# Expert stage as two passes of 39 tiles, with scatters in place of gathers, in a decoder of two layers

**Trace summary.** The page is one execution under the profiler, slowest core; times in us unless marked ns, Lnnn a source line. Parts: engine busy times, 40 slices in busy tenths (PEclk is TensorE's granted clock), DMA queues, the critical chain, the costliest instruction groups (busy, mean ns, idle before and its releaser), DMA issues. The chain is left out here.

```text
span 2732.5 us, 49486 instructions
## 1 busy us (share of the span) xinstructions
PE 2354.2 (86%) x16048; PEld 1842.8 (67%) x16048; DVE 1869.3 (68%) x4490; ACT 1643.3 (60%) x3283; POOL 1352.9 (50%) x1313
## 2 busy tenths in 40 slices
PE   5999999669999958999999999986999898599881
PEld 3667676559999835565665656654787777599881
DVE  3888888545656437777777777772777777477783
ACT  3777777545555426776766767663444343388883
POOL 4777777453334255455454545521556565202556
PEclk9999999779999978999999999996999999799996
DMA  2222222152222001111111111113233433355896
GB/s 62 73 67 74 70 71 66 40 168 73 86 65 66 18 29 32 42 39 43 41 41 42 38 42 39 33 39 127 86 117 121 137 124 107 128 160 181 275 279 199
DMA packets 236524, 241.65 MB, mean 88 GB/s; under 512 B 36926, under 2 KB 222528, under 8 KB 236144
## 3 DMA queue, kind: packets, MB, share of 16 engines
q1 hardware_dynamic: 214704, 192.11, 23.0%
q0 software_dynamic: 20480, 46.39, 5.3%
q10 hardware_dynamic: 1088, 0.00, 0.0%
HBM read 132.78 MB, written 101.25 MB: 86 GB/s over the span
## 5 line engine op out<-in xcount | busy, mean ns | idle before, releaser
L1554 DVE TENSOR_REDUCE f_nm<-f_raw 128x4 f32<-128x1024 f32 x256 | 312.8, 1222 | 107.5 <-PE f_raw L1667 104.6
L1390 POOL TENSOR_TENSOR f_hm<-f_hm,f_mhalf 128x64 f32<-128x64 f32 x32 | 366.4, 11449 | 2.7
L1459 ACT ACTIVATE f_PT<-f_sco 128x1024 f32<-128x1024 f32 x256 | 262.2, 1024 | 99.1 <-PE f_sco L1684 98.7
L2399 POOL DMA_INDIRECT d_pick<-expert_out,e_out_slots x128 | 133.2, 1041 | 221.7 <-DMA expert_out<-d_eo 135.7
L916 ACT ACTIVATE b_hT<-b_H,b_b1r 128x512 f32<-128x512 f32 x128 | 88.4, 691 | 162.4 <-PE b_H L1046 147.0
L1684 PE MATMUL f_sco<-f_q4T,f_k4T 64*128 64x256 f32 x1024 | 130.9, 336 | 51.0 <-DMA f_q4T<-f_nmT 36.6
L1925 POOL DMA_INDIRECT expert_in<-g_xm,e_slots x128 | 129.8, 1014 | 40.2 <-issue 37.0
L677 PE MATMUL a_bank<-a_w,a_xnT 128*128 128x512 f32 x256 | 127.1, 621 | 21.9 <-ACT a_xnT L394 21.9
L1061 PE MATMUL b_O<-b_w2l,b_hTh 128*128 128x256 f32 x512 | 145.9, 285 | 0.0
L1061 PE MATMUL b_O<-b_w2h,b_hTh 128*128 128x256 f32 x512 | 144.7, 283 | 0.0
L1061 PE MATMUL b_O<-b_w2h,b_hTl 128*128 128x256 f32 x512 | 143.6, 280 | 0.0
(11 more groups left out here) (368 smaller groups left out, 7722.3 us busy)
## 6 DMA issues: line engine op xcount, KB each, us to landing
e_xs<-expert_in SPq DMA_DIRECT2D x85, 256.0 KB, 3.3
expert_out<-d_eo SPq DMA_DIRECT2D x85, 256.0 KB, 2.5
x_scratch<-a_x SPq DMA_DIRECT2D x64, 256.0 KB, 3.1
b_w<-in_L_ffn_W_dram SPq DMA_DIRECT2D x16, 1024.0 KB, 5.7
a_x<-in_x_dram SPq DMA_DIRECT2D x32, 256.0 KB, 3.8
a_cx<-in_ctx_dram SPq DMA_DIRECT2D x32, 256.0 KB, 3.4
f_x<-x_scratch SPq DMA_DIRECT2D x32, 256.0 KB, 2.7
f_q4T<-f_nmT SPq DMA_DIRECT2D x128, 64.0 KB, 2.3
```

The source lines that it names most:

```text
L1390: g.tensor_tensor(hm[b % 2][:, :], hm[b % 2][:, :], mhalf[:, :], ALU.pow).then_inc(hroot, 1)
L1459: s.activation(PT[n % 3][:, t, :, :], heads(SCO), ACT.Exp, scale=float(DH) ** -0.5).then_inc(probs_ready, 1)
L1554: v.tensor_reduce(nm[:, t, g * HG:(g + 1) * HG], heads(RAW), AX.X, ALU.max, negate=True)\
L2399: g.indirect_dma_start(pick[b % GR][:, t, c, :], None, ex.eo_d[k], bass.IndirectOffsetOnAxis(ap=ex.out_slots[:, b, t, c:c + 1], axis=0), b ...
```

**Timings so far.**

| what | value |
|---|---|
| time, median of 3 | 2748.13 us (2747.97 to 2748.63) |
| span of the profiled execution | 2732.5 us |
| TensorE busy | 2354.2 us, 86% |
| VectorE busy | 1869.3 us, 68% |
| ScalarE busy | 1643.3 us, 60% |
| GpSimd busy | 1352.9 us, 50% |
| DMA, mean over the span | 88 GB/s |
| input tile e_xs, 256 KB, from issue to landing (median) | 3.3 us |
| one gather (128 rows of 1 KB) on GpSimd, mean of 128 | 1.04 us |
| first transpose of the expert stage | at 2369.83 us |

**Reference program.**

```python
x = x + _L1_xattn_ref(_layernorm(x, axis=-1), ctx_1024, ...)      # the cross pass
x = x + _L1_ffn_ref(_layernorm(x, axis=-1), gate_w, gate_b, w1, b1, w2, b2)  # the expert stage

def _L1_ffn_ref(x, gate_w, gate_b, w1, b1, w2, b2):
    scores = xf @ gate_w + gate_b                     # 8192 x 8
    topk_s, topk_i = jax.lax.top_k(scores, 2)
    comb = jnp.zeros_like(scores).at[jnp.arange(n)[:, None], topk_i].add(topk_s)
    h = jnp.maximum(jnp.einsum('nd,edh->neh', xf, w1) + b1, 0.0)
    eo = jnp.einsum('neh,ehd->ned', h, w2) + b2
    out = jnp.einsum('ne,ned->nd', comb, eo)
```

**Change tried.** Each token's row, its normalized row, its two gate values, the slot of the second expert and its own number are packed into one row of 2,176 bytes (2 x 272 numbers) and scattered into the queue of its first expert; the normalized half is scattered into the queue of its second expert (1,088 bytes). The expert stage works through 39 tiles of the first queue, adds the weighted result to the row itself and scatters the sum to the row's place in part_d (the second queue's order); then through 39 tiles of the second queue, whose sums of the first pass are loaded from part_d, and scatters the result into the output. The gathers, the stores of the expert outputs and of the rows x5, and their loads are gone. Every odd tile fetches the low part of its first weights from a copy in DRAM. The rows of the first 17 tiles are laid out in small pieces during the cross pass, the rest after its last batch. There are eight input buffers, and one is loaded again when its scatter has landed.

The diff, cut to its core:

```diff
+        self.NE, self.TILE, self.RAW, self.D = NE, 2 * P, 6, D
+        self.W = D + 16
+        self.OUT_OF_RANGE = 1 << 18
+        self.region = B * S + self.TILE
+        self.spare = NE * self.region
+        self.rows = self.spare + self.TILE
+        self.SNAP = 3 * B // 4
+        self.EARLY = self.SNAP * S // self.TILE - (NE - 1)
+        self.TILES = B * S // self.TILE + NE - 1
+        self.WHOLE = (B * S - NE * (self.TILE - 1) + self.TILE - 1) // self.TILE
+        self.queue_d = [nc.dram_tensor("first_in", (self.rows, 2 * self.W), F32).ap(),
+                        nc.dram_tensor("second_in", (self.rows, self.W), F32).ap()]
+        self.part_d = nc.dram_tensor("first_out", (self.rows, D), F32).ap()
...
+        self.w1l = [sb(f"w1l{n}", [P, 1, C, D], F32R) for n in range(self.WR)]
         self.xs_loaded = [nc.alloc_semaphore(f"e_xs_loaded{n}") for n in range(self.XR)]
...
+    def load_tile(self, sync, m):
+        k = m // self.TILES
+        row = sync.value_load(self.row[0:1, m:m + 1], min_val=0, max_val=self.spare)
+        sync.dma_start(self.xs[m % self.XR][:, :, k:, :], self.queue_d[k][bass.ds(row, self.TILE), :]
+                       .rearrange("(p t) (k w) -> p t k w", p=P, w=self.W)).then_inc(self.xs_loaded[m % self.XR], 16)
+
+    def load_w1l(self, sync, m):
+        e = sync.value_load(self.expert[0:1, m:m + 1], min_val=0, max_val=self.NE - 1)
+        sync.dma_start(self.w1l[m % self.WR][:, :, :, :].bitcast(F32),
+                       self.w1l_d[bass.ds(e, 1), :, :, :].rearrange("e p c d -> p e c d"))\
+            .then_inc(self.w1l_loaded[m % self.WR], 16)
...
 
-            def pad(k):
-                sync.wait_ge(pads_ready, k + 1)
-                for e in range(NE):
-                    row = sync.value_load(pad_row[k][0:1, e:e + 1], min_val=0, max_val=ex.xs_d.shape[0] - ex.TILE)
-                    sync.dma_start(ex.xs_d[bass.ds(row, ex.TILE), :].rearrange("(n p) d -> p n d", p=P),
-                                   zero[:, :].unsqueeze(1).broadcast_to([P, T, D])).then_inc(pads_filed, 16)
+            def store_low(q):
+                sync.wait_ge(expert_w_split, q + 1)
+                sync.dma_start(ex.w1l_d[q, :, :, :], ex.wl[0][:, q, :, :].bitcast(F32)).then_inc(low_stored, 16)
...
-                    pad(ex.block_of(n - 5)[0])
-            sync.wait_ge(table_step, 20)
-            sync.wait_ge(pads_filed, 16 * NE)
-            for r in range(3):
-                sync.wait_ge(filed[r], 64 * len(range(r, ex.BLOCKS[0], 3)))
-            for m in range(ex.XR - 1):
-                ex.load_tile(sync, m, 0, m)
-            pad(NB_ - 1)
+                if 0 <= n - FIRST - 4 < NE:
+                    store_low(n - FIRST - 4)
+            sync.wait_ge(low_stored, 16 * NE)
+            sync.wait_ge(table_step, EARLY_STEPS)
             for r in range(YR):
-                sync.wait_ge(x5_stored[r], 16 * len(range(r, B, YR)))
+                sync.wait_ge(filed[r], 64 * len(range(r, ex.SNAP, YR)))
+            for m in range(ex.AHEAD):
+                ex.load_tile(sync, m)
+                if ex.fetched(m):
+                    ex.load_w1l(sync, m)
             sync.wait_ge(expert_b_in, 32)
-            sync.wait_ge(dummies_zero, 16 * NB_)
-            sync.wait_ge(pads_filed, 16 * NE * NB_)
+            sync.wait_ge(spare_filed, 16 * 3 * T)
...
             def file_rows(b):
                 pool.wait_ge(slot_ready, b + 1)
+                g.iota(meta[b % YR][:, :, 1, :], [[P, T], [0, 1]], base=b * S, channel_multiplier=1).then_inc(tok_ready, 1)
+                pool.wait_ge(tok_ready, b + 1)
                 stand_alone(pool, pool_passed)
                 for t in range(T):
                     for k in range(2):
-                        g.indirect_dma_start(ex.xs_d, bass.IndirectOffsetOnAxis(ap=ex.slots[:, b, t, k:k + 1], axis=0),
-                                             xm[b % 3][:, t, :], None, bounds_check=ex.xs_d.shape[0] - 1,
-                                             oob_is_err=False).then_inc(filed[b % 3], 16)
+                        slot = (first_slot[b % YR][:, t:t + 1], meta[b % YR][:, t, 0, :])[k]
+                        row = pk[b % YR][:, t, k:, :].rearrange("p k w -> p (k w)")
+                        g.indirect_dma_start(ex.queue_d[k], bass.IndirectOffsetOnAxis(ap=slot, axis=0), row, None,
+                                             bounds_check=ex.rows - 1, oob_is_err=False).then_inc(filed[b % YR], 16)
...
-
-            TABLE_STEPS = 20
+                v.scalar_tensor_tensor(first_slot[b % YR][:, :], ixf[:, :, 0], float(ex.region), pos[:, :, 0], ALU.mult, ALU.add)
+                v.scalar_tensor_tensor(meta[b % YR][:, :, 0, 0], ixf[:, :, 1], float(ex.region), pos[:, :, 1], ALU.mult, ALU.add)\
+                    .then_inc(slot_ready, 1)
+
+            tabled = [0]
+
+            def made(ins):
+                ins.then_inc(table_step, 1)
+                tabled[0] += 1
+                dve.wait_ge(table_step, tabled[0])
+
+            def whole_tiles(k):
+                made(v.tensor_scalar(count[:, :], carry[:, k, :], 1.0, None, ALU.add))
+                made(v.tensor_tensor(over[:, :, :], count[:, :].unsqueeze(2).broadcast_to([P, NE, steps]),
+                                     steps256[:, :].unsqueeze(1).broadcast_to([P, NE, steps]), ALU.is_ge))
+                made(v.tensor_reduce(whole[:, :], over[:, :, :], AX.X, ALU.add))
+
+            def sum_up(q):
+                made(v.tensor_tensor(tri_n[:, 0:q, 0:q], tri[:, 0:q, 0:q],
+                                     tiles_of[:, 0:q].unsqueeze(1).broadcast_to([P, q, q]), ALU.mult))
+                made(v.tensor_reduce(cum[:, 1:q + 1], tri_n[:, 0:q, 0:q], AX.X, ALU.add))
+
+            def lay_out_rows(at, n, q):
+                made(v.scalar_tensor_tensor(offset[:, 1:q + 1], cum[:, 0:q], float(-ex.TILE), first_row[:, 0:q], ALU.mult, ALU.add))
+                made(v.tensor_tensor(change[:, 0:q], offset[:, 1:q + 1], offset[:, 0:q], ALU.subtract))
+                made(v.tensor_tensor(past[:, 0:n, 0:q], cum[:, 0:q].unsqueeze(1).broadcast_to([P, n, q]),
+                                     tile_no[:, 0:n].unsqueeze(2).broadcast_to([P, n, q]), ALU.is_le))
+                made(v.tensor_tensor(past_n[:, 0:n, 0:q], past[:, 0:n, 0:q],
+                                     change[:, 0:q].unsqueeze(1).broadcast_to([P, n, q]), ALU.mult))
+                made(v.tensor_reduce(rowf[:, 0:n], past_n[:, 0:n, 0:q], AX.X, ALU.add))
+                made(v.tensor_tensor(rowf[:, 0:n], rowf[:, 0:n], tile_row[:, 0:n], ALU.add))
+                made(v.tensor_scalar(ex.row[:, at:at + n], rowf[:, 0:n], float(ex.spare), None, ALU.min))
+            def lay_out_experts(at, n, q):
+                made(v.tensor_tensor(past_n[:, 0:n, 1:q], past[:, 0:n, 1:q],
+                                     next_expert[:, 1:q].unsqueeze(1).broadcast_to([P, n, q - 1]), ALU.mult))
+                made(v.tensor_reduce(rowf[:, 0:n], past_n[:, 0:n, 1:q], AX.X, ALU.add))
+                made(v.tensor_scalar(ex.expert[:, at:at + n], rowf[:, 0:n], float(NE - 1), None, ALU.min))
...
+            def early_table(b):
+                if b == ex.SNAP - 1:
+                    whole_tiles(0)
+                    made(v.tensor_copy(tiles_of[:, 0:NE], whole[:, :]))
+                    made(v.tensor_copy(first_row[:, 0:NE], regions[:, :]))
+                elif b == ex.SNAP:
+                    sum_up(NE)
+                    made(v.tensor_scalar(done[:, :], cum[:, 0:NE], -1.0, float(ex.EARLY), ALU.mult, ALU.add))
+                    made(v.scalar_tensor_tensor(done[:, :], done[:, :], 0.0, whole[:, :], ALU.max, ALU.min))
+                elif b == ex.SNAP + 1:
+                    lay_out_rows(0, ex.EARLY, NE)
+                elif b == ex.SNAP + 2:
+                    lay_out_experts(0, ex.EARLY, NE)
+
+            def final_table(k):
+                whole_tiles(k)
+                made(v.tensor_tensor(ex.pad_row[k][:, :], count[:, :], regions[:, :], ALU.add))
+                if k == 0:
+                    made(v.tensor_tensor(tiles_of[:, 0:NE], whole[:, :], done[:, :], ALU.subtract))
+                    made(v.scalar_tensor_tensor(first_row[:, 0:NE], done[:, :], float(ex.TILE), regions[:, :], ALU.mult, ALU.add))
+                else:
+                    made(v.tensor_copy(tiles_of[:, 0:NE], whole[:, :]))
+                    made(v.tensor_copy(first_row[:, 0:NE], regions[:, :]))
+                made(v.scalar_tensor_tensor(first_row[:, NE:Q], whole[:, :], float(ex.TILE), regions[:, :], ALU.mult, ALU.add))
+                sum_up(Q)
+                at = (ex.EARLY, ex.TILES)[k]
+                n = ex.TILES * (k + 1) - at
+                lay_out_rows(at, n, Q + 1)
+                lay_out_experts(at, n, Q + 1)
+
             def split_weights(q):
                 k, e = ex.piece(q)
...
-    XR, ER, GR = ex.XR, 3, 4
+    N, HALF, XR, WR, ZR = 2 * ex.TILES, ex.TILES, ex.XR, ex.WR, 4
+    LOADS, PARTS, LAG = 5, 2, 2
```

(202 more changed lines are left out.)

289 lines of the change are left out of this document (98 added, 191 removed).

**Outcome.** The edit hardly moved the run time (-0.45%).

| | before | after |
|---|---|---|
| time, median of 8 executions each | 2748.11 us (2735.18 to 2751.13) | 2735.65 us (2729.82 to 2743.53) |
| span of the profiled execution | 2732.5 us | 2730.8 us |
| first transpose of the expert stage | 2369.83 us | 2367.47 us |
| last bias addition of the expert stage to the end | | 2718.5 to 2730.8, 12.3 us |

The ratio of the times is 0.9955, with an interval of 0.9941 to 0.9970: about 12 us faster, where 68 were forecast. The profiled execution of before was one of its quicker ones (the executions of before differ by 16 us), so the times tell what the change is worth, and the traces only where the time lies.

The account below looks back on a forecast made before the run. It took the undisturbed expert stage as bound by TensorE, 3.28 us a tile. Terms 23 + 44 + 15 + 12 - 5 - 12 - 20 gave 57 us off, taken as 68: 2680 us, range 2648 to 2714.

Parts of the forecast that it names:

- The tail of gathers: After the last expert tile: about 56 us of gathers shrink to an estimated 12 us, 44 us off.
- The larger tables ahead of the barrier: End of cross pass: final tables take 38 steps, about 16 us, in place of 20 that took 6.0 us.
- The wait of 14.7 us for VectorE in the cross pass: Cross pass: two tables holding TensorE up 14.7 us go, smaller pieces mostly fit beside it; 12 us gained.
- the 7 us forecast in all: Cross pass as a whole: 12 us gained at the tables, 5 us lost ahead of the barrier.
- The price of a round of the loop with the late finish: Second pass: load, matmuls, sum and two scatters make some 15 us for three tiles, 5 us each, not 3.3.
- The loss to the late finish, 20 us: Second pass, sixteen tiles finished two late: 5 us each in place of 3.3, 20 us lost.
- the first of which find buffers filled: Second pass: the first of the sixteen tiles finished two late were to have input buffers already loaded.
- The loss of 12 us over all tiles: Expert stage: about 940 KB a tile needs 290 GB/s, just above 280 seen; 12 us lost over 78 tiles.
- 557, 262 and 131 KB a tile: Expert stage, bytes a tile moves: 557 loaded, 262 scattered, 131 of weights on average; put at about 940 KB.
- may overlap: Whole kernel: the losses may overlap one another, so 68 us off was taken instead of 57.
- The sum: Whole kernel: 23 + 44 + 15 + 12 - 5 - 12 - 20 = 57 us off.
- The rival that the prediction named: Expert stage: transfers reach only 200 GB/s, 4.75 us a tile, 370 us for 78, ending about 2761 us; slower given 0.05.

**Why the prediction was wrong in size, and where it held.**

The forecast was 2680 us, 68 us less than before; the change took 2735.65 us, ratio 0.9955 (0.9941 to 0.9970), 12 us less. The direction was right; the time was missed by 56 us.

**The main cause.** The expert stage reads each tile into one of eight buffers, adds the result in place and scatters it from there, and a buffer is loaded again only when its scatter has landed. Eight buffers are too few, in both passes. In the second, where a tile is finished two tiles late, one round of load, transpose, products, sum, scatter and landing took 16.1 us and let three tiles through: 5.4 us a tile instead of 3.3. TensorE waited 24.2 us for input tiles between 2540 and 2640 us (4.1 of them at the turn between the passes), and SyncE 16.2 us for scatters, while the DMA engines were busy for 0.58 of the time from 2540 to 2600 us. In the first pass a round took 20.4 us in the median and let five tiles through: 4.1 us a tile. With twelve buffers and nothing else changed the kernel took 2699.18 us, ratio 0.982 (0.9784 to 0.9856): 37 of the 56 us. In the traces tiles 6 to 38 gave 16 us of it, and the second pass 24.

**What held.**
- The tail of gathers was to shrink from 56 us to 12: it was 12.3 us from the last bias addition to the end.
- The larger tables ahead of the barrier were to take 16 us: 15.1. The wait of 14.7 us for VectorE in the cross pass fell to 3.8. That the cross pass gained the 7 us forecast in all is not shown.
- The price of a round of the loop with the late finish was about right: 15 us for three tiles forecast, 16.1 measured in the round followed. What it would cost in all was not.

**What failed.**
- *The loss to the late finish, 20 us, was too small.* The prediction had sixteen tiles pay, "the first of which find buffers filled". None was filled: loads are issued only five tiles ahead, and the first pass had no reserve either. From tile 45 on every third tile took 8.4 to 10.4 us, and tiles 42 to 59 lost 17 x (5.28 - 3.30) = 34 us. With the late finish alone taken out these tiles took 4.07 us and the kernel 2717.56 us, ratio 0.9887: 19 us less.
- *The turn between the passes had no term.* SyncE issues in order and waits there for every scatter of the first pass, so a load behind that wait was late, and tile 42 took 9.1 us, 6 us more than it needs; with twelve buffers it still took 9.4. The late finish, which was to hide the wait at the turn, hid hardly any of it: four tiles took 19.4 us with it and 20.8 without, where 13.2 are undisturbed.
- *The loss of 12 us over all tiles was reckoned from bytes alone; the loop without the late finish had no term.* There a round serves five tiles, so even the 16.1 us of a round would be 3.2 us each, with nothing to spare, and any longer round costs. Tiles 6 to 38 lost 28 us and tiles 59 to 74 lost 17. That the engines could carry more is shown by twelve buffers: 348 GB/s instead of 297, and TensorE busy for 59.84 us of 60 instead of 50.17 from 2400 to 2460 us. (Its 557, 262 and 131 KB a tile make 950, from which its 290 GB/s follow, and not 940.)
- *8.8 MB of fills were left out.* Before, the last eight, of 256 KB each, were issued right ahead of the barrier; the change writes these 8.8 MB beside the first pass, from SyncE's queue. Written a second time they cost 16 us (2753.7 us, ratio 1.0013), in tiles 6 to 32, 4.74 us each instead of 4.14. SyncE then waited for scatters for only 3.6 us of 105 there, and in one round of its issues took 9.2 us for two tiles, so what SyncE can issue counts, and not only the bytes. What their first writing costs was not measured by itself.
- *11 us were handed back because the losses "may overlap".* The sum was 57 us and 68 were forecast. The losses lay in different stretches and added up: 28 + 40 (the 34 and the 6 above) + 17 = 85 us instead of 32. These 53 us more take the sum of 57 to 4, against 12 measured; the 8 us between are less than the 16 us over which executions of before spread, and no run places them.

The rival that the prediction named, transfers at no more than 200 GB/s and hence 4.75 us a tile, comes near the measured mean of 4.39 us a tile, but for another reason: the first pass ran at 297 GB/s, and with twelve buffers at 348.

Of the other suspects, the weights fetched from DRAM are worth little: without them the kernel took 2729.24 us (0.991 to 0.995 against 0.9941 to 0.9970 with them). With twelve buffers and no fetch together it took 2684.41 us, ratio 0.9781 (0.9759 to 0.9804), 60 us less than before and near the 68 forecast. Issuing the fetch from another queue, with twelve buffers, did not change the time (0.9813 against 0.982). With twelve buffers tiles 41 to 59 still took 4.5 to 4.7 us each; 6 to 7 us of that are tile 42 at the turn, and what holds the others stays open.

**What to carry to other kernels.**

Where a buffer is loaded, changed in place and scattered, follow one buffer all the way round, landing included, and count how many tiles one round serves: the buffers, less the tiles worked ahead, less the tiles by which the finish is late. The time of a round over that count, not the bytes over the bandwidth, is the tile's price once it exceeds what the engines need, and it has to be worked out for every stretch. An idle reader and a DMA share well below what the same engines reach elsewhere (0.58 here, against 0.99) are the mark of such a loop, though a share of 0.90, as in the first pass, does not rule it out. A queue that issues in order hands every wait on to the loads behind it, and a transfer added to it, even for a test, takes its time as well as the DMA engines'.

**What the runs showed of the hardware.**

Loads with rows of 1 to 4 KB, scatters and fills together reached 348 GB/s at a DMA share of 0.99 (twelve buffers, 2400 to 2460 us), where the rows of before had 280 at 0.93. The Trainium skill, "DMA: Bandwidth & Descriptors", section "Specifications", gives the DRAM of one core a limit of about 358 GB/s; the trace agrees in that it lies just under it, but no run shows that this limit is what held it.

Here the loop of waits also cost TensorE its clock. Between 2548.7 and 2634 us of after the granted clock stood at the lower of its two levels, 1.2 of 2.4 GHz, for some 31 us, in pieces of 3.4 to 6.8 us that follow the waits for input tiles; the mean from 2540 to 2600 us was 0.86, and 0.94 with twelve buffers. The products that a late tile delays are then slower as well (from one matmul to the next 0.21 us at 2566 us, 0.12 at 2569.4, when the upper level was back), and they are part of the next round.
